# Attention scores with one PSUM bank per row tile, token-major maxima for the first batch, and weight preparation spread in smaller pieces

### What does this kernel compute?

```python
def attn(q, k, v, mask):           # B=4, S=256, T=64, G=8 groups, R=4 heads each, 16 columns a head
    s = einsum('bsgrd,btgd->bgrst', q, k) / 4 + mask
    return einsum('bgrst,btgd->bsgrd', softmax(s), v)
def ffn(x):                        # D=512, INTER=1792, one scale per 128x128 block of weights
    h = silu(x @ deq(w1).T) * (x @ deq(w3).T)
    return h @ deq(w2).T
x = x + attn(layernorm(x), ctx, ctx, mask)
x = x + ffn(layernorm(x))
```

### What was edited?

- Scores: each of the four row tiles (32 rows of the key tile) of a group writes a bank of its own (`s_ps[:, r, 0:S]`), so that four mask matmuls are followed by four key matmuls with no wait between; before, two row tiles shared a bank and the second pair waited for the first. Value products go to bank 0 of the same tensor once it is read. The first batch keeps pairs of banks.
- First batch: the scores are also made token-major (`token_scores`), DVE takes all maxima of a 128-token tile in one reduce, and they are turned to rows once; before, each group took the chain of small reduces and transposes.
- The first batch's second norm sums stream and attention on PE, by matmuls with the identity into one bank, instead of waiting for POOL's sum.
- 8 pieces (a third of a chunk's weights) are prepared before the loop, in place of 12, and the other 34 of the first 14 chunks are spread over 38 slots, in place of 3 pieces in each of 10 steps.
- The two norms' turns move to slots 29 to 38, both tiles together; the inverse root has one instruction less; the inputs are loaded in another order; `att` has 4 buffers, `h_hi` and `h_lo` 3. The down product stays one step behind.

```diff
-EARLY = 4
-H_BUFS = 2
+H_BUFS = 3
+LAG = 1
+ATTS = 4
+EARLY = 8
+def piece_slots():
+    at = {}
+    for m in range(EARLY, 3 * CHUNKS):
+        at.setdefault((m - EARLY) * (SLOTS - 4) // (3 * CHUNKS - EARLY), []).append(divmod(m, 3))
...
-SCORE_AT = [1, 7, 13, 19]
-SHIFT_AT = [4, 10, 16, 22]
-VALUE_AT = [5, 11, 17, 23]
-FIRST_TURN, FIRST_BACK = [2, 8], [5, 11]
-SECOND_TURN, SECOND_BACK = [26, 30], [29, 33]
+SCORE_AT = [0, 7, 14, 21]
+SHIFT_AT = [3, 10, 17, 24]
+VALUE_AT = [5, 12, 19, 26]
+SECOND_TURN, SECOND_BACK = 29, 32
+FIRST_TURN, FIRST_BACK = 35, 38
...
+            def token_masks(j, banks):
+                for dst in banks:
+                    pe.matmul(dst.rearrange("p (o x) -> p o x", o=OCTS), mask_split[:, j * TILE:(j + 1) * TILE],
+                              select.unsqueeze(1).broadcast_to([P, OCTS, P]), start=True, stop=False, skip_group_check=True)
+            def token_scores(j):
+                pe.wait_ge(xn_done, j + 1)
+                banks = [s_ps, f_ps][j]
+                for o in range(OCTS):
+                    for r in range(4):
+                        last = pe.matmul(banks[:, r, o * P:(o + 1) * P], xn[32 * r:32 * r + 32, 0, o, j * TILE:(j + 1) * TILE],
+                                         keys(0, o, r), start=False, stop=(o == OCTS - 1), skip_group_check=True)
+                last.then_inc(tok_done, 1)
+            def first_shift(q):
+                pe.wait_ge(rows_done, 1)
+                pe.wait_ge(sel_done, 1)
+                for r in range(4):
+                    last = pe.matmul(PAIRS[q][:, r % 2, r // 2 * S:(r // 2 + 1) * S],
+                                     top_sel[:, r, 2 * q:2 * q + 2, :].rearrange("p w t -> p (w t)"), top_rows,
+                                     start=False, stop=(r >= 2), skip_group_check=True)
+                last.then_inc(sh_done, 1)
+            def first_sum_turn():
+                for j in range(2):
+                    for o in range(OCTS):
+                        last = pe.matmul(t_bank(0, 1, j)[:, o * P:(o + 1) * P], xs[:, o, tokens(0, j)], ident[:, :],
+                                         start=(o == 0), stop=False, skip_group_check=True)
+                last.then_inc(xs_read, 1)
+                for o in range(OCTS):
+                    pe.wait_ge(a_done, o + 1)
+                    for j in range(2):
+                        last = pe.matmul(t_bank(0, 1, j)[:, o * P:(o + 1) * P], att[:, o, j * TILE:(j + 1) * TILE], ident[:, :],
+                                         start=False, stop=(o == OCTS - 1), skip_group_check=True)
...
             def scores(q):
-                if q >= 2:
-                    pe.wait_ge(e_done, q if b > 0 else q - 1)
-                s = s_bank(q)
-                for i in range(2):
-                    for k in range(2):
-                        pe.matmul(s[:, k, i * S:(i + 1) * S], sel_p[:, :, :, :].rearrange("p w h t -> p (w h t)"), mask_split[:, :],
-                                  start=(i == 0), stop=False, skip_group_check=True)
-                    if i == 1:
-                        pe.wait_ge(s_half, 2 * (q + 1))
-                    for k in range(2):
-                        row = 32 * (2 * i + k)
-                        last = pe.matmul(s[:, k, i * S:(i + 1) * S],
-                                         kt[row:row + 32, b, 4 * o:4 * o + 4, :].rearrange("p x t -> p (x t)"),
-                                         xn[row:row + 32, b % 2, o, :], start=False, stop=False, skip_group_check=True)
+                pe.wait_ge(a_done, q)
+                for r in range(4):
+                    pe.matmul(s_ps[:, r, 0:S], select, mask_split[:, :], start=True, stop=False, skip_group_check=True)
+                for r in range(4):
+                    last = pe.matmul(s_ps[:, r, 0:S], keys(b, o, r), xn[32 * r:32 * r + 32, b % 2, o, :], start=False, stop=False,
+                                     skip_group_check=True)
...
+            def token_maxima(j):
+                dve.wait_ge(tok_done, j + 1)
+                top = tops[:, j, :, :, :]
+                dve.tensor_reduce(top[:, :, 0, :], [s_ps, f_ps][j][:, :, :].rearrange("p r (z t) -> p r z t", t=T), AX.X,
+                                  ALU.max).then_inc(top_max, 1)
+                dve.wait_ge(top_max, j + 1)
+                link(dve.tensor_reduce(top[:, :, 1, :].bitcast(F32R), top[:, :, 0, :].unsqueeze(3), AX.X, ALU.max, negate=True))
...
                 link(pool.tensor_tensor(y, v, nhalf[:, :], ALU.pow))
-                link(pool.tensor_tensor(t, y, y, ALU.mult))
-                link(pool.tensor_tensor(u, t, v, ALU.mult))
-                link(pool.tensor_scalar(z, u, -0.5, 1.5, ALU.mult, ALU.add))
+                link(pool.tensor_scalar(t, y, y, v, ALU.mult, ALU.mult))
+                link(pool.tensor_scalar(z, t, -0.5, 1.5, ALU.mult, ALU.add))
...
-                    if n in PREP:
-                        prepare(PREP[n], third)
+                    for piece in PIECES.get(3 * n + third, []):
+                        prepare(*piece)
...
             first_half(0, 0)
             first_half(0, 1)
+            first_half(1, 0)
+            first_half(1, 1)
             act.wait_ge(in_scl, 16)
             prepare(0, 0)
+            prepare(0, 1)
+            act.wait_ge(top_turned, 2)
+            act.activation(top_rows, s_ps[:, 2, 0:S], ACT.Copy).then_inc(rows_done, 1)
```

More of the change, by code:

```diff
@@ L58 @@
 LOADS, LOAD_OF = plan_loads()
[L61 to L72, removed]
-def nt(b, which, j):
-    return 2 * NORMS.index((b, which)) + j
-SCORE_AT = [1, 7, 13, 19]
-SHIFT_AT = [4, 10, 16, 22]
-VALUE_AT = [5, 11, 17, 23]
-FIRST_TURN, FIRST_BACK = [2, 8], [5, 11]
-SECOND_TURN, SECOND_BACK = [26, 30], [29, 33]
+EARLY = 8
+LATER = CHUNKS - RING
+def piece_slots():
+    at = {}
+    for m in range(EARLY, 3 * CHUNKS):
+        at.setdefault((m - EARLY) * (SLOTS - 4) // (3 * CHUNKS - EARLY), []).append(divmod(m, 3))
+    for k in range(CHUNKS, len(LOADS)):
+        p, j = 1 + (k - CHUNKS) // LATER, (k - CHUNKS) % LATER
+        for kind in range(3):
+            at.setdefault(SLOTS * p + 3 * (3 + 2 * j) + 2 * kind, []).append((k, kind))
+    return at
+PIECES = piece_slots()
+def nt(b, which, j):
+    return 2 * [(0, 0), (1, 0), (0, 1), (1, 1), (2, 0), (2, 1), (3, 0), (3, 1)].index((b, which)) + j
+SCORE_AT = [0, 7, 14, 21]
[3 more added lines that the diff above has]
+FIRST_TURN, FIRST_BACK = 35, 38
 def build(nc, xq, xr, kd, vd, mask, sel, scales, w1, w3, w2, out):
@@ L161, in build @@
         pick_done = sem("pick_done")
+        sel_done = sem("sel_done")
         mask_done = sem("mask_done")
@@ L173, in build @@
         xn_lo_done = sem("xn_lo_done")
+        xs_read = sem("xs_read")
+        tok_done = sem("tok_done")
+        top_max = sem("top_max")
+        top_done = sem("top_done")
+        top_turned = sem("top_turned")
+        rows_done = sem("rows_done")
         s_half = sem("s_half")
@@ L193, in build @@
         y_taken = sem("y_taken")
-        def s_bank(q):
-            return y_ps if q < OCTS and q % 2 == 1 else s_ps
+        PAIRS = [s_ps[:, 0:2, :], f_ps[:, 0:2, :], f_ps[:, 2:4, :], s_ps[:, 2:4, :]]
         def o_bank(q):
-            return g_ps if q < OCTS and q % 2 == 1 else o_ps
+            return PAIRS[q][:, 0, :] if q < OCTS else s_ps[:, 0, :]
         def t_bank(b, which, j):
+            if (b, which) == (0, 0):
+                return f_ps[:, 2 + j, :]
             if (b, which) == (1, 0):
-                return [o_ps, g_ps][j]
-            return u_ps if b == 0 and j == 1 else t_ps
+                return f_ps[:, j, :]
+            if (b, which) == (0, 1):
+                return PAIRS[j][:, 1, :]
+            return s_ps[:, 2 + j, :]
         def tokens(b, j):
@@ L266, in _ @@
                 load_weights(k)
-                if k >= CHUNKS and (k - CHUNKS) % (CHUNKS - RING) == RAW - 1:
-                    store((k - CHUNKS) // (CHUNKS - RING))
+                if k >= CHUNKS and (k - CHUNKS) % LATER == RAW - 1:
+                    store((k - CHUNKS) // LATER)
             store(B - 1)
@@ L276, in warm @@
                 for _ in range(count):
-                    pe.matmul(y_ps[:, 1, :], zeros[:, 0:P], zeros[:, :], start=True, stop=True)
+                    pe.matmul(s_ps[:, 0, :], zeros[:, 0:P], zeros[:, :], start=True, stop=True)
             def turn(b, which, j):
@@ L282, in turn @@
                     pe.wait_ge(in_x[2 * b + j], 16)
+                    if b >= 2:
+                        pe.wait_ge(xn_lo_done, 2 * b)
                 else:
                     pe.wait_ge(r_done, OCTS * (b + 1))
[L285 to L300, removed]
+                    if b == 1:
+                        pe.wait_ge(a_done, OCTS)
                 dst = t_bank(b, which, j)
@@ new lines, in first_scores @@
+            def first_scores(q):
+                if q < 2:
+                    pe.wait_ge(top_max, q + 1)
+                else:
+                    pe.wait_ge(rows_done, 1)
+                pair = PAIRS[q]
```

(155 more changed lines are left out.)

161 lines of the change are left out of this document (81 added, 80 removed).

### What did one profiled run look like?

How to read it: one execution, slowest core, us unless ns; L and a number is a source line. 1 busy time by engine, 2 the same in 40 slices (tenths; PEclk the granted TensorE clock), 3 DMA queues, 4 the chain that set the end, 5 groups by cost and what they waited for, 6 DMA issues and landing times.

```text
span 364.2 us, 7233 instructions
## 1 busy us (share of the span) xinstructions
PE 339.6 (93%) x2687; PEld 298.0 (82%) x2688; DVE 157.5 (43%) x370; ACT 188.9 (52%) x468; POOL 216.4 (59%) x296
## 2 busy tenths in 40 slices
PE   6797869899998999899999999999999999999995
PEld 3364438688898998788889998898899999999995
DVE  1488535456353515555454514455535313111112
ACT  2446855978977221254566621355365611666640
POOL 2616985999999611339466841354658711677760
PEclk9669869999999999999999999999999999999999
DMA  7814465434353300102211220121122211233001
GB/s 194 207 34 122 108 170 144 138 90 144 124 149 106 88 2 0 59 1 88 88 44 46 88 86 2 58 69 50 58 88 58 70 51 58 74 98 91 2 2 58
DMA packets 30402, 29.19 MB, mean 80 GB/s; under 512 B 12704, under 2 KB 19232, under 8 KB 30368
## 3 DMA queue, kind: packets, MB, share of 16 engines
q1 hardware_dynamic: 28192, 28.47, 27.4%
q10 hardware_dynamic: 2176, 0.26, 0.5%
HBM read 26.63 MB, written 2.10 MB: 79 GB/s over the span
## 4 chain that ended last, share of the span: by engine, by line
PE 66%; POOL 17%; DVE 8%; issue 6%; ACT 2%; POOLq 0%; DVEq 0%
POOL w_lo L765 8%; PE y_ps L423 6%; PE g_ps L403 6%; PE g_ps L404 5%; PE g_ps L405 5%; PE y_ps L425 5%; PE y_ps L424 5%; PE u_ps L404 5%; PE u_ps L405 5%; PE u_ps L403 5%; PE s_ps L335 4%; PE s_ps L328 3%; POOL w_raw L759 2%; PE y_ps L277 2%; POOL h_lo L782 2%
## 5 line engine op out<-in xcount | busy, mean ns | idle before, releaser
L765 POOL TENSOR_TENSOR w_lo<-w_raw,w_hi 128x512 fp32r<-128x512 f32 x87 | 110.7, 1289 | 39.5 <-ACT w_hi L661 37.6
L782 POOL TENSOR_TENSOR h_lo<-h,h_hi 128x256 fp32r<-128x256 f32 x56 | 41.3, 738 | 66.2 <-ACT h_hi L677 62.4
L657 ACT ACTIVATE w_raw<-w_raw,scl 128x128 f32<-128x128 f32 x232 | 73.5, 390 | 2.8 <-DMA w_raw<-w_dram 2.8
L423 PE MATMUL y_ps<-h_hi,w_hi 128*128 128x256 f32 x224 | 65.2, 291 | 1.4 <-POOL h_lo L782 1.3
L403 PE MATMUL g_ps<-xn_hi,w_hi 128*128 128x256 f32 x224 | 65.5, 292 | 0.0
L680 ACT ACTIVATE th<-g_ps 128x256 f32<-128x256 f32 x56 | 21.5, 384 | 84.0 <-PE g_ps L405 83.8
L403 PE MATMUL u_ps<-xn_hi,w_hi 128*128 128x256 f32 x224 | 63.3, 282 | 0.0
L424 PE MATMUL y_ps<-h_lo,w_hi 128*128 128x256 f32 x224 | 63.3, 282 | 0.0
L425 PE MATMUL y_ps<-h_hi,w_lo 128*128 128x256 f32 x224 | 63.2, 282 | 0.0
L404 PE MATMUL g_ps<-xn_hi,w_lo 128*128 128x256 f32 x224 | 63.2, 282 | 0.0
L405 PE MATMUL g_ps<-xn_lo,w_hi 128*128 128x256 f32 x224 | 63.1, 282 | 0.0
(11 more groups left out here) (105 smaller groups left out, 526.4 us busy)
## 6 DMA issues: line engine op xcount, KB each, us to landing
w_raw<-w_dram SPq DMA_DIRECT2D x87, 256.0 KB, 2.8
xs<-xr_dram SPq DMA_DIRECT2D x8, 256.0 KB, 4.3
out_dram<-xs SPq DMA_DIRECT2D x8, 256.0 KB, 2.2
kt<-kd_dram SPq DMA_DIRECT2D x24, 32.0 KB, 2.7
kt<-kd_dram ACTq DMA_DIRECT2D x8, 32.0 KB, 5.7
vp<-vd_dram SPq DMA_DIRECT2D x16, 16.0 KB, 2.2
sel_raw<-sel_dram SPq DMA_DIRECT2D x1, 192.0 KB, 2.4
mask_raw<-mask_dram SPq DMA_DIRECT2D x1, 128.0 KB, 4.3
```

Source lines behind the costliest of these rows:

```text
L423: pe.matmul(y, w_hi[:, ring, 2, o, :], hi, start=fresh, stop=False, skip_group_check=True)
L657: act.activation(raw[:, o, :], raw[:, o, :], ACT.Copy, scale=scl[:, c, kind, o:o + 1]).then_inc(wd_done[kind], 1)
L765: pool.tensor_tensor(w_lo[:, slot, kind, :, :], w_raw[:, kind, k % RAW, :, :], w_hi[:, slot, kind, :, :].bitcast(F32), ALU.subtract).then_ ...
L782: pool.tensor_tensor(h_lo[:, n % H_BUFS, :], h[:, n % H_BUFS, :], h_hi[:, n % H_BUFS, :].bitcast(F32), ALU.subtract).then_inc(h_lo_done, 1)
```

### What were the times without the change?

| | |
|---|---|
| time, median of 3 runs | 366.6 us (366.49 to 366.75) |
| profiled execution | 365.97 us, span 364.2 us |
| PE, busy share | 339.6 us, 93% |
| PE weight loads | 298.0 us, 82% |
| POOL, ACT, DVE, busy share | 59%, 52%, 43% |
| PE busy in the first 50 us | 37.27 us, granted clock 0.82 |
| first matmul of the feed-forward loop | at 53.38 us |

### What was expected?

PE was taken to bound the loop, a chain through all engines the opening. Savings of 5 + 1.5 + 8 + 0.5 = 15 us, less 1 us for new waits in the opening, gave 352.5 us, range 345 to 360.

### Did it help?

The edit cost 6.3% of the run time.

The changed kernel takes 390.64 us (median of 4 runs, 387.78 to 394.17), the kernel before 366.68 us in the same comparison; the ratio is 1.063, 95% interval 1.057 to 1.069. It is slower by 24 us, where 14 us less were forecast. The profiled execution is the one of 387.78 us, with a span of 386.0 us against 364.2.

What follows compares the result with a forecast made beforehand.

Steps and rivals of the forecast that it cites:

- Finer weight pieces: In the loop, weight preparation in finer pieces takes away perhaps 0.5 us of disturbance.
- The 1 us set aside for new waits: In the opening, new waits take 1 us off the summed saving of 15 us.
- The strongest way to the other side: Four row tiles overlap no more than two; paired turns, POOL's pieces and token-major scores lengthen waits: about 369 us; slower 0.05.
- The turns' waits: PE's waits at the norms' turns, 8.9 and 2.0 us, some two fifths inside the loop, stay as they are.
- Shorter scores: In the loop, four row tiles in four banks overlap: a group about 1.3 us, not 2.03; 0.7 less, twelve times, 8 us.
- Opening: Before the loop: last attention near 37, 5 us less; from there to the loop 10 us, not 11.5, 1.5 less.

### Why was the prediction wrong?

The forecast was 352.5 us, 14 us faster; the kernel took 390.6 us, 24 us slower, 30 us above the top of the range. The main cause is how the change reorders two engines that are not the bottleneck, ACT and POOL. The split of the hidden tile, a high half copied by ACT and a low half made by POOL, stands behind weight preparation on both. The scaling of the down weights stands so late on POOL that ACT waits for it. PE then waits for the low half of the hidden tile: 36.8 us in all, 1.3 us before. With both put back the kernel takes 358.1 us, 32.5 us less, and it is 2.3% faster than before.

- **Finer weight pieces: forecast 0.5 us less, and no new wait in the loop.** This is the step that failed. The forecast took the pieces as a matter of how evenly they lie, and did not follow where each engine's other instructions stand among them. The same edit of the loop's step carries the two moves below. The 1 us set aside for new waits was for the opening alone; the waits came in the loop, and putting the two moves back took 32.5 us away.
- **The copies' place in a step (not in the forecast).** With the hidden tile's two halves alone back at the start of a step, and the rest of the change kept, the kernel took 376.2 us, 14.4 us less. Moved late alone in the kernel before, they made it 398.5 us, 32 us slower. In the two later attention stages, undoing the move gave 5.5 and 4.7 us: the waits that this took away (2.46 us the longest) lie in the steps around the paired turns, where in the three longest POOL makes two roots ahead of the low half.
- **The scaling's place (not in the forecast).** With the scaling of the down weights alone back two pieces ahead of their rounding, the kernel took 374.2 us, 16.4 us less, of which 13.8 in the first 14 steps (106.7 to 92.9 us). Made late alone in the kernel before it gave 401.4 us, 35 us slower, and ACT's waits for scaled weights rose from 7.6 to 60.7 us. It makes the two engines take turns: POOL scales, ACT rounds, POOL subtracts. In the changed kernel ACT stood idle for 7.8 us behind two roots of POOL in this way, with a hidden tile ready for it.
- **The two don't add up to one price.** Each alone costs the kernel before as much (32 and 35 us) as both together cost the changed kernel (32.5 us). What a move costs depends on what stands around it; the kernel before with both moves was not run.
- **The strongest way to the other side** was seen in the paired turns, unoverlapped scores and POOL's load, at 369 us. Of these the turns take part: the longest waits of the changed kernel (5.5 and 6.3 us) lie at the two turns of the first 14 steps, where two roots, some 3.9 us on POOL, stood ahead of the scaling that ACT waited for. With copies and scaling back and the turns still paired, no wait of PE in those steps is over 2.1 us.
- **The turns' waits: forecast unchanged.** About right. The waits of PE for normalised tiles were 10.9 us in the kernel before, half of it in the loop (5.4 us), not two fifths. With both moves undone they are 9.9 us, 6.8 of it in the loop. In the changed kernel the loop has none; PE waited for the low half instead.
- **Shorter scores: forecast 0.7 us a group, 8 us.** Right, and a little low. A group holds PE for 1.21 us instead of 2.03, 0.82 us less, 9.8 us for twelve. It is seen in the time once both moves are undone: the two later attention stages are then 4.05 and 3.82 us shorter than before. Whether the four banks or only the missing wait between the pairs gives it, no run separates.
- **Opening: forecast 6.5 us less.** Too high: the loop starts at 48.63 instead of 53.38, 4.75 us less. The maxima were in rows at 23.40, where 24.5 was counted, but the four groups took about 4 us each, not 3, so that the last attention starts at 39.32, where 37 was counted (before at 41.91). From there to the loop it took 9.3 us, where 10 was counted (before 11.5). Part of the gain may be the clock: up to the first gate activation the mean granted clock was 0.79 before and 0.93 in the changed kernel, and in three kernels with almost the same opening this stretch took 52.10 and 51.10 us at 0.90 and 48.51 us at 1.00.
- **POOL's load in the first 14 steps (counted as nothing).** Four more pieces fall into the loop. With both moves undone these steps still take 87.5 us, 5.2 more than before; with twelve pieces before the loop again, 85.1 us. Where the other 2.8 us come from was not settled.

Part of the loss came through the clock. In the changed kernel's first 14 steps the mean granted clock is 0.92 of the full 2.4 GHz, against 1.00 before. Behind the wait of 5.46 us it is 0.50, the lower level of 1.2 GHz, for 4.5 us in which PE is never idle, and the first down matmul takes 0.55 us; in these steps it takes 0.35 to 0.36 us behind the waits of 3.02 us and less. In these steps PE is busy for 80.7 us and idle for 26.0, before for 78.5 and 3.9. Without a lower clock the shorter scores should have brought the busy time to some 74.4 us, by the 4 us that they took off it in each later stage with both moves undone. So some 6 us are an estimate of what the clock cost there; the larger part is idle time.

### What carries over to other kernels?

Where a busy engine is fed by several in-order engines, the place of each instruction in their queues is part of the critical path even at 50 to 60% busy: an instruction that feeds the bottleneck goes ahead of background work, and work of one engine that another waits for goes out two slots or pieces early, as it did here before. In a diff that moves background work, list each feeding engine's order of one step, before and after, and ask of every instruction ahead of the feeder what it may itself be waiting for. A change that combines a gain on the bottleneck with a new schedule is best tried as two: here a gain of 8 us against the kernel before (358.1 against 366.5) lay under 32 us of schedule.

### What was not expected of the hardware?

Four key matmuls of 32 rows each, in four banks, hold PE for 0.64 us, where two in two banks hold it for 0.63: the third and fourth cost nearly nothing. The two single moves, each without any added work, cost 32 and 35 us in a kernel in which ACT was 52% and POOL 59% busy.
